# Linear attention by block scheme: vector and scalar order, weight loads, sums of x, and arena addresses changed

## The diff under test

The order of loading changes: the weight pairs and the decay of head h+1 are issued before the output weights of head h, and head 1's right behind head 0's. On TensorE the values product of the first sequence moves ahead of p5. ScalarE squares before it rounds the scores, and rounds the gated output before the next copy. VectorE does the output adds at other places and two adds of the block scheme earlier. A one-element sigmoid is added on ScalarE in each head. At head 0 the sums of x are made, turned, rounded and subtracted in smaller steps: the second half of x is no longer turned as a whole; ten blocks of 128 features are turned, two of them straight from the rows of x, and each product waits for its own. A pad ahead of the arenas (the tiles of each stage) grows by 96 floats per partition.

```diff
@@ -41,7 +41,7 @@
-ARENA_PAD = 16
+ARENA_PAD = 112
...
@@ -1400,21 +1402,26 @@
                     .rearrange("p a n -> p (a n)"),
                 }
 
-                def load(h):
+                def load_pair(g, h):
                     now = h if isinstance(h, int) else e.snap(h)
                     done = 3 * h if isinstance(h, int) else e.snap(3 * h)
-                    for g, pair in enumerate(PAIRS_OF):
-                        for i, k in enumerate(pair):
-                            if late(h, 1):
-                                e.wait_ge(cw_ready[g], done)
-                            arena_left(e)
-                            e.sem_inc(may_load, 1)
-                            e.dma_start(cw_stage[g][:, i, :, :], src[k](now)).then_inc(c_loaded[k], 16)
+                    for i, k in enumerate(PAIRS_OF[g]):
+                        if late(h, 1):
+                            e.wait_ge(cw_ready[g], done)
+                        arena_left(e)
+                        e.sem_inc(may_load, 1)
+                        e.dma_start(cw_stage[g][:, i, :, :], src[k](now)).then_inc(c_loaded[k], 16)
+
+                def load_decay(h):
+                    now = h if isinstance(h, int) else e.snap(h)
                     if late(h, 1):
                         e.wait_ge(c["dec_ready"], now)
                         e.sem_inc(may_load, 1)
                     e.dma_start(dec_stage, decay[bass.ds(now, 1), :, :].rearrange("a p n -> (a p) n")
                                 ).then_inc(c["dec_loaded"], 16)
+
+                def load_out(h):
+                    now = h if isinstance(h, int) else e.snap(h)
                     if late(h, 1):
                         e.wait_ge(c["o_lo"], now)
                         e.sem_inc(may_load, 1)
@@ -1422,9 +1429,19 @@
                     e.dma_start(norm_weight[:, 0:1], norm_w[bass.ds(now, 1), :, :].rearrange("a p n -> (a p) n")
                                 ).then_inc(c_loaded["o"], 16)
 
-                load(0)
-                with e.Fori(1, HEADS) as h:
-                    load(h)
+                def load_next(h):
+                    load_pair(0, h + 1)
+                    load_pair(1, h + 1)
+                    load_decay(h + 1)
+                    load_out(h)
+
+                load_pair(0, 0)
+                load_pair(1, 0)
+                load_decay(0)
+                load_next(0)
+                with e.Fori(1, HEADS - 1) as h:
+                    load_next(h)
+                load_out(HEADS - 1)
 
             def c_tensor(e):
                 def chunk(j):
@@ -1467,18 +1484,24 @@
                     if late(n, 1):
                         e.wait_ge(c["summed"], n * 3)
                     else:
-                        e.wait_ge(c["t_ready"], 8)
+                        e.wait_ge(c["t_ready"], 4)
                     product(g, Z_B, WS1 + S1, "T1", True).then_inc(c["z_made"], 1)
 
                 def p6(g, h):
+                    if is_int(h, 0) and not g:
+                        e.wait_ge(c["t_ready"], 6)
                     e.wait_ge(c["copied"], (h * 2 + g) * 3 + 1)
                     product(g, X_B, WS1 + S2, "T2", False).then_inc(c["x_made"], 1)
 
                 def p7(g, h):
+                    if is_int(h, 0) and not g:
+                        e.wait_ge(c["t_ready"], 8)
                     e.wait_ge(c["copied"], (h * 2 + g) * 3 + 2)
                     product(g, X_B, WS1 + S3, "T3", False).then_inc(c["x_made"], 1)
 
                 def p4(g, h):
+                    if is_int(h, 0) and not g:
+                        e.wait_ge(c["t_ready"], 10)
                     e.wait_ge(c["copied"], (h * 2 + g) * 3 + 3)
                     product(g, X_B, A22, "T4", False).then_inc(c["x_made"], 1)
 
@@ -1530,14 +1553,18 @@
                     three(e, banks[bank][:], y_h[:, b, chunk(i)], y_l[:, b, chunk(i)], o_hi, o_lo,
                           True, True).then_inc(c["o_made"], 1)
 
-                def turn_sums(e):
-                    e.wait_ge(c["t_rows_done"], 4)
-                    for j in range(8):
+                def turn_sums(first, last):
+                    for j in range(first, last):
+                        if j < 2:
+                            e.wait_ge(norm_done[2], TILES)
+                        else:
+                            e.wait_ge(c["t_rows_done"], j // 2)
                         if j >= 4:
                             e.wait_ge(c["t_ready"], j - 3)
                         for i in range(CHUNKS):
-                            op = e.transpose(banks[SUM_BANK + j % 4][:, chunk(i)],
-                                             t_rows[:, j // 2, i, j % 2 * P:(j % 2 + 1) * P], identity[:])
+                            rows = acc[:, CHUNKS + i, D // 2 + j * P:D // 2 + (j + 1) * P] if j < 2 else \
+                                t_rows[:, j // 2 - 1, i, j % 2 * P:(j % 2 + 1) * P]
+                            op = e.transpose(banks[SUM_BANK + j % 4][:, chunk(i)], rows, identity[:])
                         op.then_inc(c["t_turned"], 1)
 
                 def body(h):
@@ -1553,17 +1580,19 @@
                         out_tile(a - 1, 1, 0)
                     p2(0, h)
                     if is_int(h, 0):
-                        second_half2(e, "tensor")
-                        turn_sums(e)
+                        turn_sums(0, 4)
                     if attend:
                         scores(a, 1, 0)
                         scores(a, 1, 1)
+                        values(a, 0)
                     p5(0, h)
                     if old:
                         out_tile(a - 1, 1, 1)
-                    if attend:
-                        values(a, 0)
+                    if is_int(h, 0):
+                        turn_sums(4, 8)
                     p6(0, h)
+                    if is_int(h, 0):
+                        turn_sums(8, 10)
                     if attend:
                         scores(a, 1, 2)
                     if old:
@@ -1691,6 +1720,12 @@
                         e.wait_ge(c["o_made"], a * 8)
                     e.activation(o_hi, o_stage, ACT.Copy, scale=norm_weight[:, 0:1]).then_inc(c["o_hi"], 1)
 
+                def sums_high(first, last):
+                    for j in range(first, last):
+                        e.wait_ge(c["t_turned"], j + 1)
+                        e.activation(t_dst(sum_hi, x_hi, j), banks[SUM_BANK + j % 4][:], ACT.Copy
+                                     ).then_inc(c["t_hi"], 1)
+
                 def body(h):
                     units, attend = not is_int(h, HEADS), late(h, 1)
                     a = h - 1
@@ -1699,14 +1734,11 @@
                     if units:
                         if attend:
                             e.wait_ge(c["part_ready"], h * 4)
+                        if is_int(h, 0):
+                            weights_high(e, 0, 0, 2)
                         copy(0, h, 0, kq[:, K0, :])
                         if is_int(h, 0):
-                            second_half2(e, "scalar")
-                            for j in range(8):
-                                e.wait_ge(c["t_turned"], j + 1)
-                                e.activation(t_dst(sum_hi, x_hi, j), banks[SUM_BANK + j % 4][:], ACT.Copy
-                                             ).then_inc(c["t_hi"], 1)
-                            weights_high(e, 0, 0, 2)
+                            sums_high(0, 8)
                         weights_high(e, 1, h, 0)
                         weights_high(e, 1, h, 1)
                         e.wait_ge(c["summed"], h * 6 + 1)
@@ -1714,13 +1746,15 @@
                         part_high(h, 0, 1, k_h[:, 0, :], kq[:, K0, :])
                         weights_high(e, 1, h, 2)
                     if attend:
+                        squares(a, 0)
                         scores_high(a, 1, 0)
                         scores_high(a, 1, 1)
-                        squares(a, 0)
+                        out_high(a, 0)
                     if units:
                         copy(0, h, 1, kq[:, K1, :])
-                    if attend:
-                        out_high(a, 0)
+                        if is_int(h, 0):
+                            sums_high(8, 10)
+                    if attend:
                         scores_high(a, 1, 2)
                     if units:
                         copy(0, h, 2, kq[:, Q1, :])
@@ -1765,6 +1799,7 @@
                         if attend:
                             e.wait_ge(c["y_done"], a * 2 + 2)
                         copy(1, h, 2, gate_f[:, 1, :])
+                        e.activation(sigmoid_of_eps, eps[:], ACT.Sigmoid)
                         e.wait_ge(c["summed"], h * 6 + 5)
                         nonlinear(ACT.Sigmoid, gate_f[:, 1, :])
                         e.wait_ge(c["x_made"], h * 8 + 8)
@@ -1779,9 +1814,9 @@
 
             def t_dst(kept, in_x, j):
 
-                if j < 2:
-                    return in_x[:, j, SEQ:TOK]
-                return kept[:, j // 2 - 1, j % 2, :]
+                if j < 4:
```

(76 more changed lines are left out.)

## What the kernel has to compute

```python
qkv = silu(hidden @ qkv_w.T).reshape(b, s, 32, 3, 128)
q, k, v = qkv[..., 0, :], qkv[..., 1, :], qkv[..., 2, :]          # by head
def step(kv, blk):                                                # blocks of 32 tokens
    scores = einsum('bhnd,bhmd->bhnm', cq, ck) * diag_decay
    intra = einsum('bhnm,bhmd->bhnd', scores, cv)
    inter = einsum('bhnd,bhde->bhne', cq * q_decay, kv)
    kv_next = kv * block_decay + einsum('bhnd,bhne->bhde', ck * k_decay, cv)
    return kv_next, intra + inter
attn = scan(step, 0, blocks)
normed = norm_w * attn * rsqrt(mean(attn * attn, -1) + 1e-5)
x = layernorm(x + (sigmoid(hidden @ gate_w.T) * normed) @ out_w.T)
```

## Where the time went without the edit

| | before |
|---|---|
| time, median of 3 runs | 3108.47 us (3108.35 to 3111.74) |
| the profiled execution | 3108.66 us |
| its span | 3106.8 us |
| TensorE matmul busy | 2914.5 us (94%) |
| VectorE busy | 2079.8 us (67%) |
| ScalarE busy | 1368.3 us (44%) |
| GpSimd busy | 1849.8 us (60%) |

### One profiled run, no edit

How to read it: one execution, slowest core, us unless ns; L and a number is a source line. 1 busy time by engine, 2 the same in 40 slices (tenths; PEclk the granted TensorE clock), 3 DMA queues, 4 the chain that set the end, 5 groups by cost and what they waited for, 6 DMA issues and landing times.

```text
span 3106.8 us, 61481 instructions
## 1 busy us (share of the span) xinstructions
PE 2914.5 (94%) x21860; PEld 2493.5 (80%) x21860; DVE 2079.8 (67%) x4130; ACT 1368.3 (44%) x2513; POOL 1849.8 (60%) x1798
## 2 busy tenths in 40 slices
PE   7999999999799999999997899999999999999898
PEld 6888888888699998989995777777777777777686
DVE  5667666676667776777775666666666666666656
ACT  4445444454222121111213666666666666666321
POOL 7777777777777777777753555555544455553000
PEclk9999999999899999999998999999999999999899
DMA  3111111110233333332221111111111111110111
GB/s 94 38 44 34 32 23 37 43 17 10 75 95 83 92 86 83 82 86 79 78 58 38 41 41 41 41 41 41 41 41 46 45 50 41 41 41 24 51 51 35
DMA packets 173494, 159.61 MB, mean 51 GB/s; under 512 B 53168, under 2 KB 137264, under 8 KB 173328
## 3 DMA queue, kind: packets, MB, share of 16 engines
q1 hardware_dynamic: 117552, 91.06, 9.7%
q10 hardware_dynamic: 15552, 56.63, 5.2%
q0 software_dynamic: 40224, 9.60, 3.9%
HBM read 150.50 MB, written 6.68 MB: 51 GB/s over the span
## 4 chain that ended last, share of the span: by engine, by line
PE 72%; DVE 10%; issue 5%; ACT 5%; DMA 3%; POOL 2%; SPq 1%; ACTq 0%; DVEq 0%; POOLq 0%
PE bank L969 18%; PE bank L400 18%; PE bank L402 16%; PE bank L401 16%; DMA plain_c<-in_qkv_w_dram 3%; PE bank L561 2%; DVE rounded_c L1846 2%; DVE bf_code L1225 1%; ACT plain_c L1652 1%; POOL plain_c L1971 1%; DVE acc L1144 1%; POOL plain_c L1969 1%; DVE rounded_c L1822 1%; ACT rounded_c L1656 1%; ACT plain_c L1649 1%
## 5 line engine op out<-in xcount | busy, mean ns | idle before, releaser
L788 POOL DMA_INDIRECT gathered_rows<-in_codebook_dram,codes_at x1232 | 1220.0, 990 | 377.0 <-issue 375.1
L969 PEld LDWEIGHTS bank<-bf_code 128*128 128x128 bf16 x10560 | 594.0, 98 | 23.7 <-issue 19.9
L969 PE MATMUL bank<-bf_code 128*128 128x128 bf16 x10560 | 602.9, 220 | 10.5 <-DVE bf_code L1225 10.5
L400 PE MATMUL bank<-rounded_c 128*128 128x512 f32 (+3 forms) x1152 | 428.1, 372 | 80.2 <-ACT plain_c L1649 41.1
L402 PE MATMUL bank<-rounded_c 128*128 128x512 f32 (+3 forms) x1152 | 419.9, 364 | 0.0
L401 PE MATMUL bank<-rounded_c 128*128 128x512 f32 (+3 forms) x1152 | 419.4, 364 | 0.0
L1976 POOL TENSOR_TENSOR rounded_c<-plain_c,rounded_c 128x512 fp32r<-128x512 f32 (+2 forms) x192 | 288.9, 1525 | 119.5 <-ACT rounded_c L1637 119.4
L400 PEld LDWEIGHTS bank<-rounded_c 128*128 128x128 f32 x1152 | 219.2, 190 | 148.4 <-ACT plain_c L1649 68.4
L1967 POOL TENSOR_TENSOR plain_c<-plain_c 128x256 f32<-128x256 f32 x128 | 92.8, 746 | 406.3 <-DMA plain_c<-in_qkv_w_dram 392.5
L400 PE MATMUL bank<-rounded_a 128*128 128x512 f32 (+3 forms) x768 | 275.1, 358 | 10.7 <-DVE rounded_a L732 8.2
L1096 ACT ACTIVATE fp_code<-plain_code,row_shift 128x1024 f16<-128x1024 int32 x110 | 126.1, 1147 | 348.6 <-DVE bf_code L1225 303.0
(11 more groups left out here) (156 smaller groups left out, 5874.7 us busy)
## 6 DMA issues: line engine op xcount, KB each, us to landing
plain_code<-in_picked_rows_dram ACTq DMA_DIRECT2D x108, 512.0 KB
plain_c<-in_qkv_w_dram SPq DMA_DIRECT2D x96, 256.0 KB, 3.2
gathered_rows<-in_codebook_dram,codes_at POOLq DMA_INDIRECT x1232
plain_a<-in_w_q_dram SPq DMA_DIRECT2D x8, 1024.0 KB, 5.4
plain_a<-in_w_o_dram SPq DMA_DIRECT2D x8, 1024.0 KB
plain_c<-in_gate_w_dram SPq DMA_DIRECT2D x32, 256.0 KB, 4.5
plain_c<-in_decay_dram SPq DMA_DIRECT2D x32, 256.0 KB, 4.5
plain_c<-in_out_w_dram SPq DMA_DIRECT2D x32, 256.0 KB, 2.5
```

The lines of the kernel that those rows point to most:

```text
L400: e.matmul(out_ap, l_hi, r_hi, start=start, stop=False, skip_group_check=read_between)
L788: e.indirect_dma_start(gathered_rows[0:m, t % 2, k, c * CODE:(c + 1) * CODE], None, codebook, bass.IndirectOffsetOnAxis(ap=codes_at[0:m, t ...
L969: op = e.matmul(banks[G_BANK + q % PICK_RING][:, g * P:(g + 1) * P], row_hot[:, q // 2 % 2, b, at:at + P], part[:, b, :], start=(b == 0 an ...
```

## On the chip

The edit saved 2.8% of the run time.

The changed kernel takes 3022.59 us (median of 4 runs, 3021.03 to 3028.52) against 3109.18 us before on the same chip: ratio 0.9724, 95% interval [0.9707, 0.9741], some 87 us less. The profiled execution of the changed kernel was the longest of its four (3028.52 us), so the two traces differ by 3106.8 - 3026.7 = 80.1 us of span.

A forecast was written before the change was run, and what follows sets the result against it. The prediction took TensorE, busy nearly throughout linear attention's steady part, to lose time at two waits a head. 3108.5 - 68 (waits) - 10 (start of the stage) = 3030 us, range 3006 to 3068.

The forecast's parts named there:

- The first wait begins in the load queue: Steady linear-attention heads: TensorE's wait for the ScalarE copy, 34.9 us in all, starts with the late-issued next weight pair.
- Each of the two waits: Steady linear-attention heads: TensorE waits for the ScalarE copy (34.9 us) and output-bank add (34.0 us); most of 2.4 us a head returns.
- its way to the other side: Linear-attention heads: moved arena addresses or reordered queues make a new 2.5 us wait a head, 3118 us; slower 0.05.
- The third add is done before its bank is wanted, so the second wait goes: Steady heads: earlier values product, square first and spread adds remove most of TensorE's 34.0 us wait for the output-bank add.
- 68 us from the steady heads: Linear attention: gain counted from both TensorE waits, out of at most 74 us (2.4 us x 31 heads).
- About 10 us from the start of the stage: Start of linear attention: turning the sums of x one by one saves about 10 of TensorE's 21.7 us idle.
- The moved arenas count as zero: Arena addresses, moved by the larger pad: counted as zero in the forecast time.

## Review

### Why the prediction was right in its time, and where its steps failed

The main cause of the measured gain of 87 us is the order of loading together with the order of work on VectorE and ScalarE (with the values product earlier on TensorE and the small sigmoid). Together, with the old sums of x and the old addresses, they took 3045.55 us against 3109.42 us before. Alone, the loads took 3104.56 us and the orders 3118.86 us, against 3112.86 us. The forecast was 3030 us within 3006 to 3068 us; 3022.59 us was measured.

- *The first wait begins in the load queue.* Right: with the new order of loading alone TensorE's wait for the ScalarE copy, 34.9 us before, had no line left.
- *Each of the two waits (TensorE's for the ScalarE copy, and for the VectorE add that frees the output bank) is won back by its own part of the change.* Wrong, and this is the step that mattered. When the weights come early, GpSimd makes its large low part of them earlier, and it then meets VectorE's low parts of the scores: the pair took 3.36 us, a second wait for a VectorE add came into each head, and 8 us were left of the gain. When VectorE's add was put behind that pair, so that the pair ran before GpSimd's instruction, the kernel with the loads alone took 3072.96 us instead of 3104.56. That the pair's 3.36 us fell to 1.58 us with one move on VectorE shows that the meeting of the two engines held the gain back. The prediction had named a new wait in each head as its way to the other side, but for the addresses or the queues, not for two engines that meet. In the changed kernel the orders keep this pair clear: TensorE enters the second part of a head without a wait, VectorE's add ahead of the pair does not wait for TensorE, and the pair goes ahead of GpSimd's instruction.
- *The third add is done before its bank is wanted, so the second wait goes.* Of the four output adds of a sequence the third was; the second was not. The values product and the gating were moved earlier, and with them the pair of low parts, to where GpSimd works; it took 3.07 us instead of 1.47, the second add stands behind it, and TensorE waited 32.1 us in all where it had waited 34.0. The step went by the order in VectorE's program and priced nothing for GpSimd running beside it. With GpSimd's sum of squares moved behind the pair, no other engine's list changed, the wait went from the steady heads and the kernel took 2986.16 us.
- *68 us from the steady heads.* It was 76.5 us, though one of the two waits remained. TensorE turns (transposes) the values twice in each head; from the first turn of the stage to the last it took 1157.8 us before, 1112.4 us with the loads and that one move on VectorE, 1088.7 us with the loads and the orders, and 1081.4 us with the sums of x and the addresses as well: 45.4, 23.8 and 7.3 us. That the size came out near is luck, as the terms were others than those summed. Measured from start to start of TensorE's matmuls, the thirty steady second parts of a head (from its second turn to the next head) won 109.6 us: 42.5 us at the add that frees the output bank, 43.1 us at the ScalarE copy, 12.9 us at a wait that the prediction does not have, and 11.0 us elsewhere. The thirty first parts gave 35.5 us back, nearly all of it to the same add in its new place: they take 14.46 us, and 13.38 us once the sum of squares is out of the way. So only some 7 us were won at the add.

  The rows price the waits too low. Before, TensorE's first matmul behind the turn waited:

```profile
2211.77 0.60 PE L1495 MATMUL bank<-identity,plain_c 128*128 128x128 f32 x4
2213.55 0.50 PE L400 MATMUL bank<-rounded_c 128*128 128x512 f32 x1 [1.18 <-DVE plain_c L1792]
```

After, it did not:

```profile
2212.40 0.60 PE L1518 MATMUL bank<-identity,plain_c 128*128 128x128 f32 x4
2212.75 0.48 PE L401 MATMUL bank<-rounded_c 128*128 128x512 f32 x1
```

  From start to start that is 1.78 us against 0.35 us: the wait cost 1.43 us where its row says 1.18. The row counts from the modelled end of the matmul before, while an unhindered one starts ahead of that end. The wait that is missing in the prediction is TensorE's for a VectorE add of the block scheme. Its row showed little (before, 1740 to 2820 us), but it stood in each second part:

```profile
PE bank L400 <- DVE plain_c L1818: 2.4, 14, 0.2
```

```profile
2215.49 0.39 PE L402 MATMUL bank<-rounded_c 128*128 128x512 f32 x1
2216.05 0.50 PE L400 MATMUL bank<-x_hi,rounded_c 128*128 128x512 f32 x1 [0.17 <-DVE plain_c L1818]
2216.39 0.39 PE L401 MATMUL bank<-x_lo,rounded_c 128*128 128x512 f32 x1
```

  After:

```profile
2214.68 0.39 PE L403 MATMUL bank<-rounded_c 128*128 128x512 f32 x1
2214.91 0.39 PE L401 MATMUL bank<-x_hi,rounded_c 128*128 128x512 f32 x1
2215.13 0.39 PE L402 MATMUL bank<-x_lo,rounded_c 128*128 128x512 f32 x1
```

  These two steps take 0.90 us before and 0.45 us after (in all heads the wait cost 0.41 to 0.45 us). With the new loads and the one move on VectorE the wait was still there; with the new orders, which put this add ahead of an output add, it was gone. Of the 11.0 us elsewhere some 4 us lie in three heads whose second part took 26.0 to 26.3 us. In each, TensorE waited 1.8 to 2.3 us for the copy, and the granted clock about the end of that wait fell to the lower of its two levels, 1.2 GHz, for a time: it was 0.72 over 6 us (2080 to 2086 us in the first), where another head has 1.00 (2229 to 2235 us).
- *About 10 us from the start of the stage.* Too high: 3.6 us were measured, from 56.6 to 53.0 us up to the first turn of the values. Idle time there (1640 to 1720 us) fell from 21.7 us to 17.0 us, as 40 - 29.02 and 40 - 34.02. Even the 3.6 us are not shown to be those of the sums of x, as the granted clock differs: up to the first turn its mean was 0.77 before and 0.72 after. With the old sums, the new loads alone took 56.6 us at 0.77, and with the one move on VectorE besides 53.8 us at 0.84, though the lists of these two kernels are the same up to there. The changed kernel with the old addresses differs from the kernel with the new loads and orders by the work of head 0 alone (the sums of x): 53.4 us at 0.72 against 53.7 us at 0.85, and ratios to before of 0.9771 and 0.9796, whose intervals overlap. What the sums win at the same clock stays open.
- *The moved arenas count as zero.* They do not. With the old addresses put back the changed kernel took 3041.77 us, and the matmuls of 512 columns with the low part of x took 393 ns on average instead of 390; some 8 us of the heads are shown to be theirs. Of the rest of the 19 us between the two medians, another 8 us lie ahead of the stage (1668.6 against 1660.3 us up to its norm), but there kernels at the same old addresses differ as much (1659.4 to 1669.4 us), so it is not separated from the spread between runs.

What stays open: what part of the chip makes a matmul 3 ns longer at the old addresses was not tried, the sums of x were not run on the kernel before by themselves, and the moves that make up the new orders were not run one by one.

### What to carry to other kernels

A wait that is traced to a late load is worth only what the engine behind it leaves of it: when an input comes earlier, look at what its consumer will then run beside, and price the neighbour's instructions as they are when both run. Where VectorE and GpSimd both work on operands in SBUF (the on-chip memory), the place of an instruction decided its length here (1.58 or 3.36 us for the same pair), so short VectorE work that frees a bank belongs ahead of GpSimd's long pieces, or GpSimd's deferrable pieces behind it. Two parts of a change that each win little or nothing (8 us and none here) can win together (64 us), so a part that fails alone is not yet shown to be useless. And a wait is priced from the starts of the matmuls around it: a row that showed 2.4 us in all stood for 12.9 us.

### What the runs showed of the hardware

VectorE's tensor_tensor with both inputs in SBUF waited behind a running GpSimd instruction. In the changed kernel the pair of low parts took 1516 and 1637 ns beside GpSimd, where the shortest of the same two widths (512 and 384 columns) took 742 and 544 ns. A VectorE instruction with one input in PSUM, the memory of TensorE's output banks, kept its length beside GpSimd: the add of the block scheme that began at 2213.22 us, while GpSimd summed weights (2212.39 to 2214.14 us), took 0.69 us as elsewhere. The Trainium skill says so in "SBUF — State Buffer", section "Who interferes with whom": a VectorE instruction with two SBUF inputs contends with a GpSimd instruction that reads SBUF, and the later one is blocked for as long as the other runs. The traces agree: the first of the pair began at 2206.51 us and took 1.52 us, through the end of GpSimd's instruction at 2205.07 + 2.40 = 2207.47 us and about half a microsecond more.

The matmuls of 512 columns with the low part of x took 390 ns with the arenas 384 bytes further on and 393 ns without, and a head of 35 us was 0.27 us shorter. I had not expected the place of operands in SBUF to be seen in a matmul's length at all.
